# Routing lists from one-hot products, and expert results added straight into the output

**Profile.** The page is one execution under the profiler, slowest core; times in us unless marked ns, Lnnn a source line. Parts: engine busy times, 40 slices in busy tenths (PEclk is TensorE's granted clock), DMA queues, the critical chain, the costliest instruction groups (busy, mean ns, idle before and its releaser), DMA issues. The chain is left out here.

```text
span 5122.2 us, 135628 instructions
## 1 busy us (share of the span) xinstructions
PE 4752.6 (93%) x55600; PEld 3849.3 (75%) x55600; DVE 2456.3 (48%) x7338; ACT 2124.7 (41%) x4722; POOL 1600.8 (31%) x2443
## 2 busy tenths in 40 slices
PE   3999997999959999999999999999999989399997
PEld 2566775666638888888888888888888888286775
DVE  3665554566525555555555555555555543012222
ACT  0443442455525545554455445554554442021221
POOL 0000002566633333333333333333333321403443
PEclk6999997899969999999999999999999999699998
DMA  3112110000000000000000000000000003221223
GB/s 85 24 24 48 34 34 6 1 1 2 1 16 2 9 2 9 9 9 4 7 9 9 6 5 9 9 9 2 9 9 9 2 16 88 51 54 33 35 35 79
DMA packets 78911, 102.97 MB, mean 20 GB/s; under 512 B 14038, under 2 KB 67617, under 8 KB 78050
## 3 DMA queue, kind: packets, MB, share of 16 engines
q1 hardware_dynamic: 42006, 57.32, 4.4%
q0 software_dynamic: 17392, 15.32, 2.0%
q10 hardware_dynamic: 18907, 21.66, 1.8%
HBM read 59.00 MB, written 41.53 MB: 20 GB/s over the span
## 5 line engine op out<-in xcount | busy, mean ns | idle before, releaser
L2110 PE MATMUL PS<-th_kT,th_qg 64*125 64x274 f32 x10560 | 1417.0, 400 | 0.0
L1826 POOL TENSOR_TENSOR th_qg<-th_qT,th_th 128x180 f32<-128x180 f32 x1760 | 847.8, 504 | 1625.9 <-PE PS L2110 1615.0
L2016 ACT ACTIVATE th_P<-PS 110x600 f32<-110x600 f32 x880 | 647.5, 736 | 1126.0 <-PE PS L2097 1126.0
L1933 DVE TENSOR_REDUCE th_nmx<-PS 125x1 f32<-125x548 f32 x880 | 641.4, 729 | 874.7 <-PE PS L2110 874.6
L2097 PEld LDWEIGHTS PS<-th_mixn,th_P 61*110 61x110 f32 x17600 | 980.4, 173 | 102.1 <-issue 24.2
L2110 PEld LDWEIGHTS PS<-th_kT,th_qg 64*125 64x125 f32 x10560 | 939.3, 184 | 141.6 <-issue 0.2
L2097 PE MATMUL PS<-th_mixn,th_P 61*110 61x60 f32 x17600 | 976.0, 254 | 1.8 <-ACT th_P L2016 1.8
L2026 ACT ACTIVATE th_P<-PS,th_nb 125x548 f32<-125x548 f32 x880 | 621.4, 706 | 106.7 <-DVE th_nb L1936 106.7
L1220 POOL TENSOR_SCALAR ga_P<-ga_P,ga_rw 110x110 f32<-110x110 f32 (+4 forms) x240 | 265.7, 1119 | 212.2 <-DVE ga_rw L1380 212.2
L2129 PE MATMUL PS<-th_P,th_v 110*32 110x90 f32 (+1 forms) x11520 | 254.9, 247 | 2.5 <-issue 1.5
L2129 PEld LDWEIGHTS PS<-th_P,th_v 110*32 110x32 f32 x11520 | 234.0, 112 | 30.2 <-issue 29.2
(11 more groups left out here) (325 smaller groups left out, 6486.5 us busy)
## 6 DMA issues: line engine op xcount, KB each, us to landing
pf_xT<-pf_spill SPq DMA_DIRECT2D x32, 412.5 KB, 5.4
ex_w<-in_L_ffn_W ACTq DMA_DIRECT2D x17, 576.0 KB
pf_spill<-pf_xT SPq DMA_DIRECT2D x16, 412.5 KB, 3.7
ex_turned<-th_rT SPq DMA_DIRECT2D x16, 412.5 KB, 3.1
ez_x<-ex_turned SPq DMA_DIRECT2D x32, 206.2 KB
ex_tokens<-th_xn SPq DMA_DIRECT2D x16, 330.0 KB
ex_result<-X SPq DMA_DIRECT2D x16, 330.0 KB
X<-in_txt ACTq DMA_DIRECT2D x3, 1320.0 KB
```

The costliest lines, as they stand in the source:

```text
L1826: ins = pool.tensor_tensor(qg[:, m % SB, :, 64 * s:64 * s + HQ].rearrange("p c (h n) -> p c h n", n=QH), qT[:, im % 2, :, at + s * QH:at + ...
L1933: dve.tensor_reduce(nmx[:, p:p + 1], PS[0:MR, bank:bank + 2, 0:HK], AX.XY, ALU.max, negate=True) \
L2016: act.activation(P2[:, :, :, at * QT:(at + 1) * QT].rearrange("p t h (s n) -> p s (t h) n", s=2), PS[0:R, MB:MB + 2, 0:VO].rearrange("p s ...
L2110: ins = pe.matmul(PS[0:MR, bank + a, 0:HK], qg[s, p, c, 0:MR], kT[s, im % 2, c, :], start=c == 0, stop=c == NC - 1)
```

**Starting point.**

| | us |
|---|---|
| time, median of 3 runs | 5113.34 (5103.83 to 5138.06) |
| the profiled execution, its time / its span | 5124.11 / 5122.2 |
| PE busy | 4752.6 (93%) |
| DVE / ACT / POOL busy | 2456.3 / 2124.7 / 1600.8 |
| common stage, first products begin to last one's end | 4228.12 to 4627.30 |
| an image late in it, its first products' start to the next's | 4590.22 to 4608.74 |
| chosen stage, first gather's issue to last add's issue | 4633.22 to 5088.40 |
| the copy into the output is issued; end of the span | 5097.23; 5122.2 |

**Task.**

```python
# L1 attention (12 heads of 16)
attn = einsum('bhnd,bhmd->bhnm', q, k) * scale
attn = einsum('gh,bhnm->bgnm', th1_w, attn) + th1_b[None, :, None, None]
attn = softmax(attn)
attn = einsum('gh,bhnm->bgnm', th2_w, attn) + th2_b[None, :, None, None]
out = einsum('bhnm,bhmd->bhnd', attn, v).transpose(0, 2, 1, 3).reshape(B, N, D)
return out @ wo.T + bo
...
# L1 experts: xt is (8768, 192), W1 (9, 192, 768), W2 (9, 768, 192)
route_prob = softmax(xt @ Ws + bs); p = max(route_prob); routes = argmax(route_prob)
h = gelu(einsum('td,edf->tef', xt, W1) + b1); out = einsum('tef,efd->ted', h, W2) + b2
common = out[:, 0, :]; sel = out[token, routes[token]]
final = where(routes == 0, common * (p / p), p * sel + (1 - p) * common)
```

**Patch.** The lists are made on chip: slot numbers are split into tile and lane, VectorE writes one-hot rows for both (two groups of eight token tiles in each of images 6 to 10), and TensorE multiplies them into one bank of token numbers and weights. An unused lane takes the token that the same lane has in a full tile, with weight zero. The common stage then has three banks instead of four for its second product. The chosen stage loses its barrier, its second turn and its result buffer: the output rows are written by the common stage, and each slot tile is added to them. W1 now is the stationary operand, in two halves of 64 rows that work side by side, so Gelu's result comes out already turned; VectorE copies a tile's W1 (128 x 1152) and ScalarE runs Gelu in six pieces with b1 as bias. The tokens are stored with each 64 columns twice (1,536 bytes a row), by ten DMAs per image instead of two, and are gathered four tiles ahead instead of two. In the attention, eight heads fill all 128 rows of one block, so the output projection contracts over two blocks instead of three. The diff, cut to its core:

```diff
-    wo = keep("wo", [128, HG, D])
+    wo = keep("wo", [128, 2, D])
...
                     sp.wait_ge(rn_in, im + 1)
-                    rows_of = tokens[im * N:(im + 1) * N]
-                    sp.dma_start(rows_of[0:N - LAST].rearrange("(t r) d -> r t d", r=R), xn[:, 0:T - 1, :]).then_inc(saved, 16)
-                    sp.dma_start(rows_of[N - LAST:N], xn[0:LAST, T - 1, :]).then_inc(saved, 16)
+                    rows_of = tokens[im * N:(im + 1) * N].rearrange("n (c a d) -> n c a d", c=NC, a=2)
+                    for a in range(2):
+                        for t in range(T):
+                            sp.dma_start(rows_of[t * R:t * R + rows(t), :, a, :],
+                                         xn[0:rows(t), t, :].rearrange("p (c d) -> p c d", c=NC)).then_inc(saved, 16)
...
-                        dve.tensor_scalar(oT[:, 0:2, g * GQ:g * GQ + nq], PS[:, bank, 0:2 * nq].rearrange("p (g n) -> p g n", g=2),
-                                          one[:, 0:1], None, ALU.add)
-                        dve.tensor_scalar(oT[:, 2, g * GQ:g * GQ + nq], PS[:, bank + 1, 0:nq], one[:, 0:1], None, ALU.add) \
-                           .then_inc(summed, 1)
+                        dve.tensor_tensor(oT[:, :, g * GQ:g * GQ + nq], PS[:, bank, 0:2 * nq].rearrange("p (g n) -> p g n", g=2),
+                                          one[:].unsqueeze(2).broadcast_to([128, 2, nq]), ALU.add).then_inc(summed, 1)
...
-                            for c in range(HG):
-                                ins = pe.matmul(to, oT[:, c, t * R:(t + 1) * R], wo[:, c, :], start=c == 0, stop=c == HG - 1)
+                            for c in range(2):
+                                ins = pe.matmul(to, oT[:, c, t * R:(t + 1) * R], wo[:, c, :], start=c == 0, stop=c == 1)
...
-                                    h = hg * 4 + j
-                                    ins = pe.matmul(PS[32 * j:32 * j + 32, bank + hg // 2, hg % 2 * nq:(hg % 2 + 1) * nq],
-                                                    v[:, b % 2, t, h, :], P2[:, t, h, 0:nq], start=t == 0, stop=t == T - 1)
+                                    if hg < 2:
+                                        h, at, c = 2 * j + hg, (2 * j + hg) * 32 - hg * HD, 0
+                                    else:
+                                        h, at, c = 8 + j, (8 + j) * 32, 1
+                                    ins = pe.matmul(PS[32 * j:32 * j + 32, bank, c * nq:(c + 1) * nq],
+                                                    v[:, b % 2, t].rearrange("p h d -> p (h d)")[:, at:at + 32], P2[:, t, h, 0:nq],
+                                                    start=t == 0 and hg != 1, stop=t == T - 1 and hg != 0)
...
-    tokens = nc.dram_tensor("ex_tokens", (B * N + SL, D), F32, kind="Internal").ap()
-    listed = nc.dram_tensor("ex_listed", (SLOT_TILES * SL, 2), F32, kind="Internal").ap()
-    result = nc.dram_tensor("ex_result", (B * N + SL, D), F32, kind="Internal").ap()
+    tokens = nc.dram_tensor("ex_tokens", (B * N + SL, 2 * D), F32, kind="Internal").ap()
+    result = out.rearrange("b n d -> (b n) d")
...
+                def raise_chosen(act, j):
+                    act.wait_ge(cprod, j + 1)
+                    act.wait_ge(wcopied, j + 1)
+                    if j >= 2:
+                        act.wait_ge(vprod, j - 1)
+                    if j == 0:
+                        act.wait_ge(yprod, T * B)
+                    for f in range(FC):
+                        act.activation(ch[:, j % 2, f, :], PS[:, 2 + 2 * (j % 2) + f // 3, f % 3 * SL:(f % 3 + 1) * SL], ACT.Gelu,
+                                       bias=cb[:, j % 2, f:f + 1]).then_inc(cgelu, 1)
...
+                    for j in range(NS):
+                        act.wait_ge(xturned, j + 1)
+                        if j >= 2:
+                            act.wait_ge(cprod, j - 1)
+                        act.activation(cxT[:, j % 2].rearrange("p c n -> p (c n)"), PS[:, j % 2, 0:NC * SL], ACT.Copy).then_inc(xcopied, 1)
+                        if j:
+                            raise_chosen(act, j - 1)
+                    raise_chosen(act, NS - 1)
...
-                    for i in range(NT):
-                        n = rows(i % T)
-                        pool.indirect_dma_start(listed, bass.IndirectOffsetOnAxis(ap=slot[0:n, i:i + 1], axis=0),
-                                                mine[0:n, i, :], None).then_inc(written, 16)
-                    pool.wait_ge(written, 16 * NT)
-                    pool.dma_start(lists[:], listed.rearrange("(t p) o -> t p o", p=SL)).then_inc(listed_in, 16)
...
+                    def pick(j):
+                        if j >= AHEAD:
+                            pool.wait_ge(xturned, j - AHEAD + 1)
+                        pool.indirect_dma_start(cx[:, j % AHEAD].rearrange("p c n -> p (c n)"), None, tokens,
+                                                bass.IndirectOffsetOnAxis(ap=token_of[:, j:j + 1], axis=0)).then_inc(gathered[j % AHEAD], 16)
+
+                    pool.wait_ge(found, 1)
+                    for j in range(AHEAD):
+                        pick(j)
+                    pool.wait_ge(kept, 32 * B)
+                    for j in range(NS):
+                        if j + AHEAD < NS:
+                            pick(j + AHEAD)
+                        pool.wait_ge(scaled, j + 1)
+                        if j:
+                            pool.wait_ge(sent, 16 * j)
+                        pool.indirect_dma_start(result, bass.IndirectOffsetOnAxis(ap=token_of[:, j:j + 1], axis=0), cy[:, j % 2, :], None,
+                                                compute_op=ALU.add).then_inc(sent, 16)
+                    pool.wait_ge(sent, 16 * NS)
...
+                    def weigh(j):
+
+                        x_of = dve.value_load(expert_of[0:1, j:j + 1], min_val=0, max_val=E1 - 1)
+                        if j >= 2:
+                            dve.wait_ge(cprod, j - 1)
+                            dve.wait_ge(cgelu, FC * (j - 1))
+                        dve.tensor_copy(cb[:, j % 2, :], b1[:, x_of, :])
+                        dve.tensor_copy(cw[:, j % 2].rearrange("p c f n -> p (c f n)"), w1[:, x_of].rearrange("p c f n -> p (c f n)")) \
+                           .then_inc(wcopied, 1)
+
+                    def spread(a, g, n):
+                        return a[:, g * GC:(g + 1) * GC].unsqueeze(2).broadcast_to([R, GC, n])
+
+                    def one_hot(g):
+
+                        same = e[:].rearrange("p t e -> p (t e)")[:, 0:GC * SLOT_TILES].rearrange("p (i n) -> p i n", i=GC)
+                        step(dve.tensor_tensor(same, number[0:R].unsqueeze(1).broadcast_to([R, GC, SLOT_TILES]),
+                                               spread(sm, g, SLOT_TILES), ALU.is_equal))
+                        if g >= 2:
+                            dve.wait_ge(listed, g - 1)
+                        dve.tensor_tensor(lane_hot[:, g % 2], lane[:].unsqueeze(1).broadcast_to([R, GC, SL]), spread(mx, g, SL), ALU.is_equal)
+                        dve.tensor_tensor(tile_hot[:, g % 2, :, 0, :], same, spread(ident_of, g, SLOT_TILES), ALU.mult)
+                        dve.tensor_tensor(tile_hot[:, g % 2, :, 1, :], same, spread(prob, g, SLOT_TILES), ALU.mult).then_inc(onehot, 1)
+                        dve.wait_ge(onehot, g + 1)
...
+                        if LISTS <= b < LISTS + NG2 // 2:
+                            one_hot(2 * (b - LISTS))
+                            one_hot(2 * (b - LISTS) + 1)
+                        if b == B - 1:
+                            dve.wait_ge(hprod, FC * B)
+                            dve.wait_ge(w_all, NW)
+                            weigh(0)
+                            weigh(1)
...
+                    for j in range(NS):
+                        if j + 2 < NS:
+                            weigh(j + 2)
+                        x_of = dve.value_load(expert_of[0:1, j:j + 1], min_val=0, max_val=E1 - 1)
+                        dve.wait_ge(vprod, j + 1)
+                        if j >= 2:
+                            dve.wait_ge(sent, 16 * (j - 1))
+                        dve.tensor_tensor(cy[:, j % 2, :], PS[:, 6 + j % 2, 0:D], b2[:, x_of, :], ALU.add).then_inc(vcopied, 1)
+                        dve.wait_ge(vcopied, j + 1)
+                        dve.tensor_scalar(cy[:, j % 2, :], cy[:, j % 2, :], weight_of[:, j:j + 1], None, ALU.mult).then_inc(scaled, 1)
...
+                        for g in range(2 * (b - LISTS), 2 * (b - LISTS) + 2) if LISTS <= b < LISTS + NG2 // 2 else ():
+                            pe.wait_ge(onehot, g + 1)
+                            for i in range(GC):
+                                u = g * GC + i
+                                n = rows(u % T)
+                                ins = pe.matmul(PS[:, 7, 0:2 * NS], lane_hot[0:n, g % 2, i, :], tile_hot[0:n, g % 2, i].rearrange("p v n -> p (v n)"),
+                                                start=u == 0, stop=u == NT - 1)
...
```

(160 more changed lines are left out.)

162 lines of the change are left out of this document (20 added, 142 removed).

**Outcome.** New time over old: 0.958, so faster.

The changed kernel takes 4902.59 us (median of 9 runs, 4891.73 to 4914.4) against 5115.35 us (10 runs): ratio 0.958, 95% interval 0.9559 to 0.96, 212.8 us less. The prediction said 4,900 us, 4,855 to 4,955. Its profiled execution has a span of 4895.2 us (time 4896.93 us), 227.0 us under the span of before. The two spans were cut at the same events; "predicted" is the prediction's term.

The account below looks back on a forecast made before the run. TensorE was taken to bound the kernel wherever it isn't starved. Common stage, chosen stage, ends and attention summed as 5113 - 75 - 80 - 33 - 23 = 4902 us; predicted 4,900 us, range 4,855 to 4,955 us.

Parts of the forecast that it names:

- The list scatters: Common stage: the 80 scatters stall TensorE for 94.5 us; one-hot lists remove that, their products cost 20 us; net -75 us.
- The chosen stage: Slot-tile loop: 5.9 us per tile falls to 4.85 us, with TensorE needing about 4.7 us and adds 4.6 us; -80 us.
- The ends: Around the chosen stage: no barrier or cold gather before it, -8 us; no result copy after the last add, -25 us.
- The attention: Attention stage: -28 us from the projection, about 5 us lost to the last image's token store; -23 us in the sum.
- The projection's term: Attention: the output projection loses a third of about 86 us of a TensorE that is never idle; -28 us.
- The token store's term: End of attention: the last image's token store in many small packets delays the next stage by about 5 us.

**Why the prediction was right.**

The kernel went from 5115 to 4903 us and the forecast was 4,900 us. Of the 212.8 us, the chosen stage's slot tiles bring 83 us (76 steps from 5.77 to 4.68 us), the common stage, whose stall is gone, 76 us, and the barrier, the cold gather and the last copy, all gone, 41 us. These causes were named rightly. Two smaller errors of the sum nearly cancelled, and that is luck.

**The list scatters: right, in cause and size.** The forecast was that the 80 list scatters hold TensorE up and that the one-hot lists give 75 us net. The common stage fell from 399.2 to 322.8 us, 76.4 us. Without the scatters, and with nothing in their place, the kernel before took 5028.5 instead of 5121.3 us, and its common stage was 98 us shorter from first to last first product; the list products that replace them take 21 us of TensorE. Weight loads moved away from the scatters left the stall as it was (one wait of 93.8 us). With each scatter waiting for the one before it to land, TensorE went through the stage in 290.6 us beside some 35 of them, as fast as without any, although the kernel then waited 181 us for the list. The forecast took the stall for the whole time of the scatters; it is the price of scatters in a row without waits. Whether their pace or the number under way at once makes it is open.

**The chosen stage: right, by a closer call than it looked.** The forecast was 4.85 us per slot tile, from 4.7 us of TensorE and a chain of adds of about the same length. Between adds it was 5.77 us before and is 4.68 us now, 83 us in 76 tiles. This is the largest part of the outcome. TensorE's chain shows what went: 0.66 us of turned Gelu, and a first product of 2.75 us that takes 2.21 us as 36 half-height records (2.3 us had been worked out); against that the second product grew from 1.95 to 2.15 us. Each limit was then lifted alone. With a third of both products left out the pace stayed at 4.68 us, with the adds in the chain. With adds that wait only for the last but one it was 4.64 us, with TensorE in the chain. So either limit, by itself, allows what was reached, and lifting one of them brings nothing; no run lifts both.

Two stretches of the loop, before and after (length, then busy us and records of PE, PEld, DVE, ACT and POOL, granted clock, DMA share, GB/s):

```profile
4750.00:4800.00 50.00, 48.99 (x247) 37.44 (x245) 13.77 (x26) 10.73 (x18) 21.55 (x17) 1.00 0.24 37
```

```profile
4750.00:4800.00 50.00, 50.00 (x539) 46.72 (x539) 16.82 (x43) 23.66 (x77) 28.70 (x22) 1.00 0.35 63
```

TensorE's matmul time is full in the new loop, 50.00 of 50 us in nearly every stretch, which by itself would not prove that it is at its limit: it was 49 of 50 us in the old loop too. The Trainium skill says the same (Perfetto Trace Analysis, Identifying the Most-Contended Engine): matmul busy time is a poor measure and the weight loads' busy share a better one. The trace agrees: weight loads were busy 37 of 50 us in the old loop and are 46.7 of 50 us in the new one. That TensorE is at a limit there is shown by the adds that wait only for the last but one, which left the pace as it was.

**The ends: right, a little small.** No barrier and cold gather (13 us against 8 forecast), and no copy after the last add (27 us against 25).

**The attention: the mis-sized step.** The forecast was 28 us from a shorter projection and 5 us lost in the last image's token store, 23 us net; in the attention and its tail it was 13.1 - 3.5 = 9.6 us. The projection's term held: with the three-block values and projection put back, the attention took 24 us more. The token store's term did not.

The store was counted at the end only, as a delay of 5 us, and there it cost 4 to 6 us: from the last values record to the next stage's first product it took 27.6 us in the changed kernel and 29.7 us with the new store and three blocks, against 23.7 us before. But with the ten-part store the attention itself also ran 7 to 11 us longer than with the two-part store and the same products, and it was the values product that grew, its records from 208.0 to 217.7 us in one form. What the rows show beside it is TensorE's granted clock. One such product took 4.73 us where the one before had taken 2.53 us, with a mean granted clock of 0.66 in the 10 us around it, so at the lower level (1.2 GHz) for most of the time; TensorE had worked without a break before it, and the clock fell as 20 records of nine columns ended. Summed over the attention in stretches of 50 us, one minus the granted clock times the length, that is 6, 6, 9.5 and 9.5 us in four kernels with the old store, and 17.5, 17.5, 18 and 19 us in four with the new one. These are single executions, but the two groups do not overlap. Why the clock falls more with the new store stays open: the slow product began 70 us after that image's ten stores had been issued.

**What the sum hid.** The span of the changed kernel's profiled execution has 15 us less in stages that the change leaves alone. By the other profiled executions that is not the change: the setup behind these stages began between 1463.8 and 1477.2 us in the changed kernel and its three variants, and between 1468.4 and 1480.1 us in the kernel before and its three. Without it the spans differ by 211.7 us, which is what the medians say (212.8 us). The terms forecast too large (attention, 13 us) and too small (chosen stage and ends, 11 us) nearly cancel.

**What to carry to other kernels.**

Look for one long wait that begins and ends with a burst of small DMAs of another engine, and price it by leaving the burst out; indices that must be sorted into lists can be made by one-hot products in a stage where TensorE has the data anyway, at 21 us instead of 98 us here. When a loop's busiest engine is relieved, work out the next serial chain as well (here adds that wait for each other), with the traffic that will run beside it, not as it is when the queue is empty. A DMA that is cut into more and smaller parts is worth a look beside the compute that it overlaps, not only where something waits for it: here 7 to 11 us of the attention went with it, by a way that stays open.

**What was not expected of the hardware.**

- A run of GpSimd scatters that do not wait for each other, one every 1.3 us, nearly stopped the other engines, while the mean DMA share was 0.08 (between 4350 and 4400 us of the kernel before). TensorE had ended the first two parts of an image's first product by 4349.93 us; ScalarE's Gelu of the second part began 70 us later, after a wait of 32.9 us for a signal:

```profile
4420.23 0.72 ACT L2240 ACTIVATE ez_h<-PS,ex_bz 128x550 f32<-128x550 f32 x1 [32.91 <-remote]
```

One at a time, one every 4.7 us, 35 scatters beside the same stage cost TensorE nothing. By what path the other engines are held up is not shown.
- A scatter of 110 times 8 bytes into DRAM took 3.9 us from the start of its issue to its landing in the median (2.7 us at least, 10.6 us at worst), with no other scatter under way; 0.99 us of it is GpSimd's own time. The Trainium skill (DMA: Bandwidth & Descriptors, Anatomy of one DMA) puts the fixed time of a DMA from GpSimd at some 2 us, most of it the receipt of the last write; the trace has nearly twice that, and the measurement decides.
- Adds to DRAM in a row took 4.68 us each beside gathers of 1,536-byte rows, and 4.29 to 4.32 us for the last ones, with no gather beside them.
